# Self attention with the diagonal's blocks of 384 and 128 queries as one unit of work

**Trace summary.** How to read it: one execution, slowest core, us unless ns; L and a number is a source line. 1 busy time by engine, 2 the same in 40 slices (tenths; PEclk the granted TensorE clock), 3 DMA queues, 4 the chain that set the end, 5 groups by cost and what they waited for, 6 DMA issues and landing times. The chain is left out here.

```text
span 955.7 us, 17917 instructions
## 1 busy us (share of the span) xinstructions
PE 827.1 (87%) x5381; PEld 358.7 (38%) x5384; DVE 726.1 (76%) x2011; ACT 596.7 (62%) x840; POOL 246.9 (26%) x285
## 2 busy tenths in 40 slices
PE   6968559999899998999999989788999788868585
PEld 4623213333333333333333343544455434531253
DVE  2869958888788887888888942567776465779797
ACT  2632326767476775666776667466775665379885
POOL 2000021122111221112211145321333211236076
PEclk9966659999899998999999999798999978979799
DMA  7665254322113221122221323787777665321022
GB/s 243 172 205 175 61 158 118 93 71 67 49 51 93 70 71 56 51 81 70 71 70 46 103 65 112 165 237 215 205 199 212 188 183 161 102 89 67 0 78 99
DMA packets 83536, 110.50 MB, mean 116 GB/s; under 512 B 26861, under 2 KB 57970, under 8 KB 80370
## 3 DMA queue, kind: packets, MB, share of 16 engines
q1 hardware_dynamic: 81522, 109.07, 38.9%
q10 hardware_dynamic: 1920, 0.25, 0.2%
HBM read 66.12 MB, written 42.40 MB: 114 GB/s over the span
## 5 line engine op out<-in xcount | busy, mean ns | idle before, releaser
L1319 ACT ACTIVATE tl_probs<-tl_scores_ps 128x1024 f32<-128x1024 f32 (+3 forms) x384 | 294.5, 814 | 162.0 <-PE tl_scores_ps L1082 161.2
L668 DVE CUSTOM_DVE_ANT_0 sa_unused<-sa_mx_ps,sa_mask 128x512 bf16<-128x512 f32 (+3 forms) x512 | 222.1, 486 | 38.3 <-PE sa_mx_ps L651 33.5
L651 PE MATMUL sa_mx_ps<-sa_k_aug,sa_q_aug 96*128 96x512 bf16 (+3 forms) x768 | 218.8, 347 | 21.4 <-DVE sa_part_max L668 11.7
L1082 PE MATMUL tl_scores_ps<-sa_q_aug,sa_k_aug 98*128 98x512 bf16 (+3 forms) x768 | 185.9, 333 | 23.0 <-DVE sa_guard L692 6.6
L672 DVE TENSOR_REDUCE sa_part_max<-sa_mx_ps 128x1 f32<-128x512 f32 x256 | 165.0, 684 | 29.4 <-PE sa_mx_ps L651 27.3
L1097 PE MATMUL tl_u_ps<-tl_probs,sa_v_aug 128*32 128x512 f32 (+3 forms) x1536 | 167.0, 508 | 2.1 <-POOL tl_probs L1523 2.0
L1523 POOL TENSOR_SCALAR_AFFINE_SELECT tl_probs<-tl_probs 128x512 f32<-128x512 f32 x128 | 81.4, 637 | 336.4 <-ACT tl_probs L1319 336.1
L651 PEld LDWEIGHTS sa_mx_ps<-sa_k_aug,sa_q_aug 96*128 96x128 bf16 x768 | 70.8, 99 | 177.4 <-DVE sa_part_max L668 105.3
L1082 PEld LDWEIGHTS tl_scores_ps<-sa_q_aug,sa_k_aug 98*128 98x128 bf16 x768 | 64.5, 99 | 98.1 <-ACT tl_probs L1319 37.6
L1372 ACT ACTIVATE tl_probs<-tl_scores_ps 77x1024 f32<-77x1024 f32 x64 | 65.0, 1015 | 49.8 <-PE tl_scores_ps L1162 49.8
L1626 DVE TENSOR_REDUCE tl_row_max<-tl_scores_ps 128x4 f32<-128x308 f32 x128 | 54.4, 464 | 12.4 <-PE tl_scores_ps L1146 12.1
(11 more groups left out here) (172 smaller groups left out, 1056.8 us busy)
## 6 DMA issues: line engine op xcount, KB each, us to landing
u_self<-tl_u_sb SPq DMA_DIRECT2D x32, 256.0 KB, 2.5
u_cross<-tl_u_sb SPq DMA_DIRECT2D x30, 256.0 KB, 5.2
q_parts<-pj_parts SPq DMA_DIRECT2D x8, 768.0 KB, 3.7
sa_q_aug<-q_parts SPq DMA_DIRECT2D x16, 384.0 KB
xq_parts<-tl_parts SPq DMA_DIRECT2D x8, 768.0 KB, 6.6
sa_q_aug<-xq_parts SPq DMA_DIRECT2D x16, 384.0 KB, 6.2
pj_xT<-in_xT SPq DMA_DIRECT2D x8, 512.0 KB, 5.6
sa_q_aug<-q_parts SPq DMA_DIRECT2D x16, 256.0 KB
```

Source lines behind the costliest of these rows:

```text
L651: mm = pe.matmul(self.mx_ps[:, f % NMAX, at:at + w], self.q_aug[0:ROWS, g, h, c * P:(c + 1) * P], self.k_aug[0:ROWS, g, k0:k0 + w], start= ...
L668: last = nc.vector.tensor_tensor_reduce(self.unused[:, f % self.NMAX, at:at + w], scores_in, self.mask[:, TH - w:TH], 1.0, -3.0e38, ALU.ad ...
L1082: mm = pe.matmul(scores_ps[:, x, y, 0:w], k_self[0:ROWS + 2, g, kb * P:(kb + 1) * P], q_self[0:ROWS + 2, g, 2 * x + y, half * TH + q0:half ...
L1319: nc.scalar.activation(probs[:, u % NBUF, 2 * x:2 * x + 2, 0:w], scores_ps[:, x, :, 0:w], ACT.Exp, scale=QK_SCALE).then_inc(self_exp, 1)
```

**Timings so far.**

- time, median of 3 runs: 956.38 us (956.05 to 961.06)
- the profiled execution: 957.81 us, span 955.7 us
- TensorE matmuls, busy: 827.1 us, 87%
- VectorE, busy: 726.1 us, 76%
- ScalarE, busy: 596.7 us, 62%
- GpSimd, busy: 246.9 us, 26%
- exponentials of the self attention, ScalarE: 294.5 us in 384 instructions
- masks, GpSimd: 81.4 us in 128 instructions

**Task.**

```python
def _L0_attn_ref(x, Wq, bq, Wk, bk, Wv, bv, Wo, bo):
    ...
    q = _apply_rotary(q, freqs)
    k = _apply_rotary(k, freqs)
    k = jnp.repeat(k, rep, axis=1)
    v = jnpp = jnp.repeat(v, rep, axis=1)
    scores = jnp.einsum('bhqd,bhkd->bhqk', q, k) / jnp.sqrt(jnp.float32(HD))
    causal = jnp.tril(jnp.ones((Tx, Tx), dtype=bool))
    scores = jnp.where(causal[None, None], scores, -jnp.inf)
    attn = jax.nn.softmax(scores, axis=-1)
    ctx = jnp.einsum('bhqk,bhkd->bhqd', attn, v)
    ...

x = _layernorm(x + _L0_attn_ref(x, ...), axis=-1)
x = _layernorm(x + _L0_xattn_ref(x, ctx_1024, ...), axis=-1)
x = _layernorm(x + _L0_ffn_ref(x, ...), axis=-1)
```

**Patch.** Each half of the diagonal has now three units and not four: 512 queries, the blocks of 384 and of 128 queries side by side in one 512 wide unit, and 256. A group has ten units. The mask of the joint unit takes two instructions. The exponentials go round four buffers, counted through the groups, and room for them is made by laying `sums_f` into a tile of the projections. `LATE` is 4 in place of 5, and the work hung on the old twelve units goes by the table `PLACES`.

```diff
--- before.py
+++ after.py
@@ -87,7 +87,7 @@
             att = Attention(nc, attention, keep, ident)
             with ExitStack() as first:
                 over = project(nc, first, io, scratch, ident, att, xv, xk_pt, ctx_stored)
-                attend(nc, keep, io, scratch, ident, att, residual, x2T, xv, xmax, weights, ctx_stored, over)
+                attend(nc, keep, io, scratch, ident, att, residual, x2T, xv, xk_pt, xmax, weights, ctx_stored, over)
         ffn(nc, keep, io, scratch, ident, residual, x2T, xmax, weights, out)
 
 
@@ -508,11 +508,13 @@
 
     units = []
     for half in range(2):
-        diagonal = range(NT * half, NT * half + NT)
-        blocks = diagonal if half == 0 else [kb for pair in zip(range(NT), diagonal) for kb in pair]
-        for kb in blocks:
-            first = max(0, kb - NT * half)
-            units.append((half, kb, first * P, TH - first * P, kb in diagonal))
+        diagonal = [NT * half + k for k in range(NT)]
+        whole = [[(diagonal[0], 0, TH, 0)], [(diagonal[1], P, TH - P, 0), (diagonal[3], TH - P, P, TH - P)],
+                 [(diagonal[2], 2 * P, 2 * P, 0)]]
+        full = [[(kb, 0, TH, 0)] for kb in range(NT * half)]
+        order = whole if not full else [full[0], whole[0], full[1], whole[1], full[2], whole[2], full[3]]
+        for blocks in order:
+            units.append((half, blocks, sum(x[2] for x in blocks), blocks[0][0] in diagonal))
     return units
 
 
@@ -573,10 +575,11 @@
         self.fills = fills = max_fills()
         self.NU, self.NF = NU, NF = len(units), len(fills)
         self.NMAX = NMAX = 3
-        self.LATE = LATE = 5
+        self.LATE = LATE = 4
+        self.FIRST_HALF = sum(x[0] == 0 for x in units)
         SLOT_SHARE = (2, 3, 3)
 
-        slot_work = [part * (x[3] + 64) for x in units for part in SLOT_SHARE]
+        slot_work = [part * (x[2] + 64) for x in units for part in SLOT_SHARE]
         slot_end = [sum(slot_work[:k + 1]) / sum(slot_work) for k in range(3 * NU)]
         head_start = 1 - slot_end[3 * LATE - 1]
         self.EARLY = EARLY = int(NF * head_start)
@@ -698,7 +701,7 @@
     nc.vector.tensor_scalar(scale, largest, MIN_RANGE, 1.0 / QP, ALU.max, ALU.mult).then_inc(done, 1)
 
 
-def attend(nc, keep, io, scratch, ident, att, residual, x2T, xv, xmax, weights, ctx_stored, over):
+def attend(nc, keep, io, scratch, ident, att, residual, x2T, xv, xk_pt, xmax, weights, ctx_stored, over):
 
 
 
@@ -706,8 +709,10 @@
     units, by_slot = att.units, att.by_slot
     NU, NF, EARLY = att.NU, att.NF, att.EARLY
     LATE, TURN_UNIT, TURN_AFTER = att.LATE, att.TURN_UNIT, att.TURN_AFTER
-    NDIAG = sum(x[4] for x in units)
-    NBUF = 3
+    NDIAG = sum(x[3] for x in units)
+    NFH = att.FIRST_HALF
+    PLACES = [[0], [1, 2], [3], [4], [5], [6], [7, 8], [9], [10], [11]]
+    NBUF = 4
     k_self, v_self, guard_self, guard_self_done = att.k_aug, att.v_aug, att.guard_in, att.guard_done
     N = 2 * B
     M = N * NG
@@ -743,7 +748,8 @@
         w_largest = m_.sb("w_largest", [P, 2])
         w_of_all = m_.sb("w_of_all", [1, 2])
         w_inv = m_.sb("w_inv", [P, 2])
-        sums_f = m_.sb("sums_f", [P, N, TH // 8])
+        sums_f = xk_pt[:, :, :, :].rearrange("p s c t -> p (s c) t").rearrange("p s t -> p (s t)")[
+            :, 0:2 * N * TH // 8].bitcast(F32).rearrange("p (n j) -> p n j", n=N)
 
         q_self = att.q_aug
         q_aug = q_self[:, :, :, :].rearrange("p g h t -> p (g h t)").rearrange("p (n g h t) -> p n g h t", n=2, g=NG, h=HG)
@@ -1070,7 +1076,7 @@
         @block.tensor
         def _(pe):
             def self_scores_of(b, g, u, x, after=0):
-                half, kb, q0, w, _ = units[u]
+                half, blocks, _, _ = units[u]
                 if u == 0 and x == 0:
                     pe.wait_ge(guard_self[g], b * 32 + 32)
                 if u == TURN_UNIT + 1 and x == 1 and after:
@@ -1079,25 +1085,27 @@
 
                 pe.wait_ge(self_exp, b * (NG * 2 * NU) + (g * 2 * NU + 2 * u + x + 1))
                 for y in range(2):
-                    mm = pe.matmul(scores_ps[:, x, y, 0:w], k_self[0:ROWS + 2, g, kb * P:(kb + 1) * P],
-                                   q_self[0:ROWS + 2, g, 2 * x + y, half * TH + q0:half * TH + q0 + w],
-                                   start=True, stop=True)
+                    for kb, q0, w, at in blocks:
+                        mm = pe.matmul(scores_ps[:, x, y, at:at + w], k_self[0:ROWS + 2, g, kb * P:(kb + 1) * P],
+                                       q_self[0:ROWS + 2, g, 2 * x + y, half * TH + q0:half * TH + q0 + w],
+                                       start=True, stop=True)
                 mm.then_inc(self_scores, 1)
 
             def self_values(b, g, u):
-                half, kb, q0, w, diag = units[u]
-                if u in (0, NT):
+                half, blocks, _, diag = units[u]
+                if u in (0, NFH):
 
                     pe.wait_ge(self_u, b * (NG * 2) + (g * 2 + half + 1))
                 if diag:
-                    pe.wait_ge(select_done, b * (NG * NDIAG) + (g * NDIAG + sum(x[4] for x in units[:u]) + 1))
+                    pe.wait_ge(select_done, b * (NG * NDIAG) + (g * NDIAG + sum(x[3] for x in units[:u]) + 1))
                 else:
                     pe.wait_ge(self_exp, b * (NG * 2 * NU) + (g * 2 * NU + 2 * u + 4))
-                for h in range(HG):
-                    mm = pe.matmul(u_ps[32 * h:32 * h + VW, q0:q0 + w], v_self[:, g, kb, :],
-                                   probs[:, u % NBUF, h, 0:w], start=(u in (0, NT)),
-                                   stop=(u in (NT - 1, NU - 1)), tile_position=(0, 32 * h),
-                                   skip_group_check=True)
+                for kb, q0, w, at in blocks:
+                    for h in range(HG):
+                        mm = pe.matmul(u_ps[32 * h:32 * h + VW, q0:q0 + w], v_self[:, g, kb, :],
+                                       probs[:, (g * NU + u) % NBUF, h, at:at + w], start=(u in (0, NFH)),
+                                       stop=(u in (NFH - 1, NU - 1)), tile_position=(0, 32 * h),
+                                       skip_group_check=True)
                 mm.then_inc(self_pv, 1)
 
             def open_bank(name, n, c):
@@ -1259,7 +1267,8 @@
                             if after >= k:
                                 att.fill_max(pe, *ahead(b, g, k), f)
                     if after <= 1:
-                        first_halves((1 - after) * NU + u)
+                        for k in PLACES[u]:
+                            first_halves((1 - after) * 12 + k)
 
             run_groups(pe, group)
             pe.wait_ge(s["ones_set"], 1)
@@ -1311,17 +1320,17 @@
         @block.scalar
         def _(act):
             def self_exps(b, g, u):
-                half, kb, q0, w, _ = units[u]
+                _, _, w, _ = units[u]
 
                 act.wait_ge(self_pv, b * (NG * NU) + (g * NU + u + 1))
                 for x in range(2):
                     act.wait_ge(self_scores, b * (NG * 2 * NU) + (g * 2 * NU + 2 * u + x + 1))
-                    nc.scalar.activation(probs[:, u % NBUF, 2 * x:2 * x + 2, 0:w], scores_ps[:, x, :, 0:w],
+                    nc.scalar.activation(probs[:, (g * NU + u) % NBUF, 2 * x:2 * x + 2, 0:w], scores_ps[:, x, :, 0:w],
                                          ACT.Exp, scale=QK_SCALE).then_inc(self_exp, 1)
 
             def take_self(b, g, half):
 
-                act.wait_ge(self_pv, b * (NG * NU) + (g * NU + (NT if half == 0 else NU) + NBUF))
+                act.wait_ge(self_pv, b * (NG * NU) + (g * NU + (NFH if half == 0 else NU) + NBUF))
 
                 act.wait_ge(self_stored[half], b * (NG * 16) + (g * 16 + 16))
                 nc.scalar.activation(u_sb[:, half, :], u_ps[:, :], ACT.Copy).then_inc(self_u, 1)
@@ -1419,12 +1428,13 @@
                         self_exps(b, g, u + 2)
                     elif after:
                         self_exps(*ahead(b, g, 1), u + 2 - NU)
-                    if u == NT - 1:
+                    if u == NFH - 1:
                         take_self(b, g, 0)
                     if after == 3 and u == NT:
                         order_weights()
                     if after <= 1:
-                        first_halves((1 - after) * NU + u)
+                        for k in PLACES[u]:
+                            first_halves((1 - after) * 12 + k)
                 take_self(b, g, 1)
 
             run_groups(act, group)
@@ -1514,22 +1524,24 @@
                     normalise_f(3)
 
             def group(b, g, after):
-                for u, (half, kb, q0, w, diag) in enumerate(units):
+                for u, (half, blocks, w, diag) in enumerate(units):
                     if diag:
                         pool.wait_ge(self_exp, b * (NG * 2 * NU) + (g * 2 * NU + 2 * u + 4))
                         pool.sem_inc(exp_seen, 1)
-                        block_probs = probs[:, u % NBUF, :, 0:P]
-
```

(12 more changed lines are left out.)

**After the run.** Faster: a run takes 1.6% less time than it did.

The kernel after takes 942.74 us (median of 4 runs, 937.88 to 945.56) against 956.62 us for the kernel before on the same chip (956.05 to 961.06): ratio 0.9843, 95% interval 0.9803 to 0.9884. That is 13.9 us less. The direction was as forecast and the time lies within the range, but the gain is more than twice the 6 us that the sum gave.

What follows compares the result with a forecast made beforehand. TensorE was taken to set the pace in the self attention. Joint value matmuls gave 7.0 us, up to 10 with the switches; 1 us taken back left 6 us, so 950 us, range 942 to 957.

Steps and rivals of the forecast that it cites:

- the 6 us that the sum gave: Self attention, whole change: 7.0 us gained on TensorE's value matmuls, 1 us taken back, so 6 us less.
- ScalarE's length as worth nothing: Exponentials of the merged unit: ScalarE's 0.33 us less per pair gains nothing, as it mostly waits for TensorE's scores.
- The joint value matmuls: TensorE, self attention values: one unit takes 1.06 us in place of 0.85 + 0.43, 0.22 less; 32 times, 7.0 us.
- the switch: TensorE, around the value matmuls: one change to another matmul kind goes, perhaps 0.1 us; up to 10 us with the values.
- The fourth buffer: Buffers of ScalarE's exponentials: one more adds nothing, as ScalarE shows no wait for a free one.
- I take 1 us of the gain back: Merged unit: 1 us off the gain for 637 ns more masking and a wait 2 x 218 ns longer at the turn.
- The feared other side: Merged units and turn: mask and later exponentials end last, TensorE stands 0.5 us more at these places; 962 us, slower 0.15.
- The prediction's 12 us for this case: TensorE's 0.5 us more at both merged units and the turn in every group: some 12 us beyond the gain.

**Why the prediction was right in its direction and less than half in its size.**

The main cause: a group of the self attention takes 26.85 us at full clock in place of 27.74. For 16 groups that is an estimate of 14.2 us, beside 13.9 us measured. With the values of the two joined blocks put back as two groups of matmuls, and all else left joined, the period was 27.33 us and the kernel took 952.8 us, where the kernel before took 958.7 us beside it. So 0.48 us a group come from the joint value matmuls, and 0.41 us from everything else in the change. Distances between rows below run from start to start, at full clock.

- **What bounds.** The prediction took TensorE as the engine that sets the pace and ScalarE's length as worth nothing. Right: with the joint unit's exponentials taken block by block again, 0.33 us more ScalarE time in each, the period stayed at 26.86 us. (It read VectorE's busy time as 43.9 to 44.3 us in 50; the first of its windows has 44.85.)
- **The joint value matmuls.** It priced them at 0.22 us for each joint unit and perhaps 0.1 for the switch, 7.0 to 10 us in all. The mechanism was right and so was the total, 32 x 0.24 = 7.7 us, but not each part: 0.14 us lie within the matmuls and 0.10 at the switch between the fill and the values. The 0.22 was a difference of busy times, whose ends are modelled (1.06 against 0.85 + 0.43 us). The starts lie 1.01 us apart joined, against 0.79 + 0.36. The 7.0 us that went into the sum had no switch in it, so that it met 7.7 is partly luck. The Trainium skill, TensorEngine Tiling (Array Packing), section Key Properties, says that changing the tiling mode drains TensorE. The 0.10 us agrees in direction: fills use the whole width, 96*128, and values tiles of 128*32.
- **The fourth buffer.** It was to add nothing. Right: the buffers alone gave a period of 27.74 us and a ratio of 0.998 (0.9938 to 1.0023).
- **The step that failed: "I take 1 us of the gain back", for a longer chain in the merged unit.** The sign was wrong. The change removes more waits of TensorE than it brings, 0.41 us a group or 6.6 us in all. In the kernel before, TensorE stood behind each unit of 128 queries, since its slot holds hardly any work while ScalarE takes the exponentials of wide units. Its timeline there:

```profile
313.10 0.43 PE L1097 MATMUL tl_u_ps<-tl_probs,sa_v_aug 128*32 128x128 f32 x8
313.53 0.39 PE L1082 MATMUL tl_scores_ps<-sa_q_aug,sa_k_aug 98*128 98x256 bf16 x2
313.76 0.38 PE L651 MATMUL sa_mx_ps<-sa_k_aug,sa_q_aug 96*128 96x512 bf16 x1
314.23 0.39 PE L1082 MATMUL tl_scores_ps<-sa_q_aug,sa_k_aug 98*128 98x256 bf16 x2
314.46 0.60 PE L651 MATMUL sa_mx_ps<-sa_k_aug,sa_q_aug 96*128 96x512 bf16 x3
314.99 1.06 PE L1097 MATMUL tl_u_ps<-tl_probs,sa_v_aug 128*32 128x512 f32 x8
```

  Where nothing waits, the values of 128 queries take 0.36 us to the next start, four scores of 256 take 0.43, three fills 0.64, and the switch 0.10: 1.53 us. The rows show 314.99 - 313.10 = 1.89, so 0.36 us are lost. The fill at 313.76 shows it best: the next start comes 0.47 us later, not 0.22. The same sum for the other unit of 128 (293.46 to 295.65 us, scores of 512) gives 1.95 against 2.19, so 0.24 us. That makes 0.60 us a group. With the values put back as two groups in the joint units, the same work (scores of 512, 300.82 to 302.80 us) takes 1.98 us against 1.95: the loss is gone.
- **Why it was missed.** The sum counted only waits that joining might add. The row for those that it could remove was not among the rows it rested on: between 284 and 530 us TensorE's weight loads waited for ScalarE's exponentials 43 times, 15.7 us in all, and 2 times and 0.3 us in the kernel after. And the windows gave TensorE as busy 98%. The end of a matmul in the profile is modelled: the row at 313.76 is given 0.38 us, as long with a gap behind it as without. The Trainium skill, Perfetto Trace Analysis, section Tensor Engine Instruction (MATMUL, LD_WEIGHTS), says that the profiler estimates the end of a matmul from the size of the instruction and a delay for reading SBUF. The trace agrees: one fill of 512 has 0.38 us both where the next matmul starts after 0.22 us and where it starts after 0.47 us.
- **What was found of the 0.41.** With nothing but the fills spread more evenly over the old twelve units, the waits for ScalarE fell from 43 to 25 and the period by 0.19 us to 27.56. VectorE's split moved ahead alone gave 0.06 us. The rest is read from rows and was not isolated. They close like this. Beside the 0.60 us at the short units, TensorE's start of the scores behind VectorE's split comes sooner. In the kernel before it stood there 0.80 us behind the fill:

```profile
300.15 0.38 PE L651 MATMUL sa_mx_ps<-sa_k_aug,sa_q_aug 96*128 96x512 bf16 x1
300.95 0.60 PE L1082 MATMUL tl_scores_ps<-sa_q_aug,sa_k_aug 98*128 98x512 bf16 x2 [0.41 <-DVE sa_guard L692]
```

  In the kernel after it is 0.38 us, the third and fourth row here. That is 0.42 us less:

```profile
291.37 1.07 PE L1105 MATMUL tl_u_ps<-tl_probs,sa_v_aug 128*32 128x512 f32 x8
292.67 0.28 PE L660 MATMUL tl_scores_ps<-ident,sa_row_max 128*32 128x128 f32 x1 [0.24 <-ACT tl_probs L1328]
...
293.44 0.38 PE L654 MATMUL sa_mx_ps<-sa_k_aug,sa_q_aug 96*128 96x512 bf16 x1
293.82 0.61 PE L1089 MATMUL tl_scores_ps<-sa_q_aug,sa_k_aug 98*128 98x512 bf16 x2
...
296.68 0.84 PE L654 MATMUL sa_mx_ps<-sa_k_aug,sa_q_aug 96*128 96x256 bf16 x3
297.44 1.07 PE L1105 MATMUL tl_u_ps<-tl_probs,sa_v_aug 128*32 128x384 f32 x16
```

  Two new waits stand against it. Where the maxima are turned, TensorE now stands for the joint unit's exponentials (first two rows): 1.30 us where a group of values of 512 takes 1.00, so 0.30 us. And fills wait for VectorE to free their bank: the two fills and the switch from 296.68 us on take 0.76 us where 0.53 would do. Three such places lose 0.46 us in this group, where one place lost 0.11 us before. 0.60 + 0.42 - 0.30 - 0.35 = 0.37 us, near the 0.41. So after the change it is VectorE's maxima and the turn that TensorE waits for.
- **The feared other side.** The masks in turn were to end last. They don't: TensorE's waits for the mask, 4.6 us before, are not among its waits from 284 to 530 us after. The joint unit's exponentials do end last at the turn, but TensorE loses 0.30 us there and not 0.5. The prediction's 12 us for this case also don't follow from its terms: 0.5 us a group would be 8 us, and 0.5 us at each of three places 24 us.

The two profiled executions differ also where the loop turns, and this is no merit of the change. TensorE issues nothing for 1.9 to 2.5 us at that point in both kernels. In the kernel before its clock was granted at the lower of its two levels (1.2 GHz) for a while right after, both times; after, once and shorter. Windows of 4 us, before and then after (columns as in the windows of 50 us):

```profile
253.00:257.00 4.00, 1.80 (x7) 0.98 (x8) 1.02 (x2) 2.00 (x4) 0.64 (x1) 0.76 0.20 74
257.00:261.00 4.00, 4.00 (x20) 1.20 (x18) 2.28 (x9) 0.87 (x3) 0.64 (x1) 0.50 0.48 128
261.00:265.00 4.00, 4.00 (x27) 1.17 (x26) 3.21 (x11) 2.08 (x3) 0.64 (x1) 0.89 0.35 114
```

```profile
253.00:257.00 4.00, 4.00 (x22) 1.19 (x18) 3.04 (x14) 1.26 (x2) 0.49 (x1) 0.65 0.51 142
...
361.00:365.00 4.00, 2.48 (x18) 1.03 (x19) 1.70 (x5) 1.09 (x2) 1.10 (x2) 1.00 0.48 131
365.00:369.00 4.00, 4.00 (x33) 1.69 (x31) 4.00 (x17) 2.52 (x3) 0.00 (x0) 1.00 0.42 120
```

The two groups with the loop's turn took 32.87 and 32.96 us before, 30.50 and 29.17 after; of these 6.2 us, 1.8 are the period's. Of the other 4.4, 3.4 go back at the two ends of the self attention, where the first group measured takes 28.57 us after (27.70 before) and the last 28.68 (27.96 before), longer and not 0.89 us shorter. In the first, TensorE stands 1.6 us before the scores at 163.68 us for the DMA that loads the split maxima; this wait is 1.4 to 3.3 us in the three kernels profiled with the joint unit and at most 0.7 us in the five without. In the last, VectorE's maximum over the parts at 535.88 us takes 2.36 us, as long as an addition of GpSimd that starts with it, and not the 0.17 us of the groups before; TensorE waits 1.4 us for it. Why the two happen is open. Behind the last split the kernel after takes 403.5 us against 400.4, and in the eight kernels profiled here this stretch takes 398.5 to 406.5 us, so two executions don't tell a difference there. With the joint unit's exponentials taken block by block the period was that of the kernel after, and these two groups took 32.13 and 32.07 us, as near to the kernel before as the period allows. So the gain at the turns is not the change's, and that 14.2 us by the period come so near to the 13.9 measured is partly luck.

**What to carry to other kernels.**

When the busiest engine is TensorE, measure the distance between two like events of neighbouring rounds, start to start, and compare it with the sum of the starts' distances where nothing waits; its busy share hides gaps. In a software pipeline whose items differ in size, the shortest slot is where the engines wait for each other: join small items so that every slot is about as long as the other engine's share. Here joining paid by that, and by shorter matmul groups with one switch of form fewer. Joining the values alone, in uneven slots and with another order of the units, made the group 1.03 us longer.

**What the runs showed of the hardware.**

- A switch from fills (96*128) to value matmuls on 32 columns (128*32) took 0.10 us: a fill of 512 is followed by values after 0.32 us and by scores after 0.22. A group of eight such float32 value matmuls took 0.36 us to the next start for 128 queries, 0.57 for 256, 0.79 for 384 and 1.00 for 512.
- After a pause of TensorE of 2.25 us (before the row at 255.20 us of the kernel before) the lower clock was granted, 0.50 in the window from 257 to 261 us. After one of 2.23 us (before 362.52 us of the kernel after) it stayed at 1.00. With the lower clock behind the turn that group took 30.50 to 32.96 us in the two kernels, without it 29.17, so one kernel's time can differ by a few us from run to run.
- A wait that a profile shows is not a price. TensorE's 0.43 us a group for the split maxima went away with one step sooner on VectorE, and the period fell by 0.06 us.
